# The Gram in four parts of one bank, with a fourth of the first layer ahead of each

## Chip, cores and metric

The kernel runs on 1 core of one Trainium2 chip. The metric is device time in microseconds (us) of one execution. Three timed executions of the kernel before gave a median of 392.1 us (390.24 to 394.14).

## What is computed

A recommendation tower (DLRM style) over 2,048 samples. Cut to what matters:

```python
e = stack([tbl_t[ids[:, t]] for t in range(26)], axis=1)       # 2048 x 26 x 128, float32
combined = concatenate([dense[:, None, :], e], axis=1)         # 27 slots of 128 each
inter = einsum('bfd,bgd->bfg', combined, combined)             # the Gram of the slots, per sample
z = concatenate([dense, inter[:, iu, ju]], axis=1)             # pairs f < g: 351
h = concatenate([z, dense], axis=1)                            # 607
h = maximum(h @ W_top1 + b_top1, 0)                            # 607 -> 512, the first layer
h = maximum(h @ W_top2 + b_top2, 0)                            # 512 -> 256, the second layer
y = h @ W_top3                                                 # 256 -> 1
```

## The kernel before

**Steps.** The samples go in 8 steps (numbered 0 to 7 here) of 256 samples, two tiles of 128 each; every engine runs a loop over the steps, with the first or last step partly written out on some. The work on a step is spread over three: a step's rows are fetched, its Gram made at its end, and its pairs, first layer and second layer follow in the next step and the one after, between the fetches of later steps.

**What one step does on PE, in order.** Ten small tables (the "one-hot" ones) are looked up by matmul: `unit(b, u)` (L633) multiplies the table's high and low half by a one-hot matrix that DVE has made (L506), 16 matmuls for a unit and 20 for the last, `unit(b, 9)`, whose table is larger; ACT copies the result into `emb_t` (L360). The other 16 tables are gathered by POOL with indirect DMAs (L296), 32 in a step, and turned on PE (`transposes`, L652). Between them stand, for the step before, `turn` (the Gram's columns turned, L679), `turn_pairs` (L688 to L696), and `second` (second layer, L750) for the step before that. At the step's end come, for the step before, `first` (L704), the first layer, and then this step's Gram, `gram_products` (L655).

**The first layer** is 48 matmuls of 256 columns: 4 blocks k of the input (k = 3 is the dense part, k = 0 to 2 the pairs), 4 blocks n of the output, 3 products each of split float32 halves. The outputs n = 0, 1 lie in PSUM bank `work_ps` 0 and n = 2, 3 in bank 1. Before the change `first(b, 0)` does 24 matmuls for n = 0, 1 ahead of `unit(b, 9)` and `first(b, 1)` the 24 for n = 2, 3 (with a few that end bank 0) behind it. Each stands in a branch `If(b > 0)`.

**The Gram** is 64 small products (32 by 26 outputs, one for each sample) in each of four parts (i, u): tile i, half u. Each product is two weight loads and two matmuls in the trace. A part fills one bank, and ACT copies it out with `take_gram` (L381, semaphore `gram_moved`). The banks of the four parts are 2, 0, 2, 1 (`GRAM_BANK`, L70). Part (0, 1) in bank 0 and part (1, 1) in bank 1 so wait until the two ReLUs of the first layer have been read out of those banks (`relu_hi` on ACT, L403, then `relu_lo` on DVE, L546, semaphore `h1_lo_made`), and part (1, 0) waits until part (0, 0) has been copied out.

**What sets the order.** It is written out by hand for each engine; the engines meet at semaphores only. DVE makes the one-hot matrices of the units in four buffers, half a unit each, and waits for PE to free one (`onehot_used`). POOL's gathers are paced by `released` (L304): the group (1, 0) of a step starts after the third part of the Gram of the step before (L307), the group (1, 1) after unit 1, and so on. SP loads the ids and the dense part.

Of the kernel before, what the change touches and what calls it, by code (L numbers as in the profile page):

```python
# [47 lines left out]
SPAN = 32  # L48
# [3 lines left out]
SIDE = SLOTS - 1  # L52
# [17 lines left out]
GRAM_BANK = [[2, 0], [2, 1]]  # L70
# [20 lines left out]
def build(nc, dense_t, ids, ids_t, tables, w1, w2, b2, w3, y):  # L91
# [7 lines left out]
    with ctx:  # L99
# [247 lines left out]
        def _(act):  # L347
# [31 lines left out]
            def take_gram(b, i, u):  # L379
                act.wait_ge(gram_ready, b * 4 + (2 * i + u + 1))  # L380
                act.activation(gram[:, :, i, u * HALF_QUADS:(u + 1) * HALF_QUADS],  # L381
                               work_ps[GRAM_BANK[i][u]].rearrange("r (q g) -> r g q", g=SPAN)[:, 0:SIDE, :], ACT.Copy)\
                   .then_inc(gram_moved, 1)
# [65 lines left out]
            with act.Fori(1, STEPS) as b:  # L449
# [22 lines left out]
                relu_hi(b - 1, 0)  # L472
                take_onehot(b, 9)
                relu_hi(b - 1, 1)
                dense_hi(b)
                for i in range(2):
                    for u in range(2):
                        take_gram(b, i, u)
# [9 lines left out]
        def _(dve):  # L488
# [108 lines left out]
            with dve.Fori(1, STEPS) as b:  # L597
# [14 lines left out]
                relu_lo(b - 1, 0)  # L612
                with dve.If(b < LAST):
                    make_table(b + 1, 0)
                relu_lo(b - 1, 1)
                dense_lo(b)
                with dve.If(b < LAST):
                    make_table(b + 1, 1)
# [11 lines left out]
        def _(pe):  # L630
# [24 lines left out]
            def gram_products(b, i, u):  # L655
                if (i, u) == (0, 0):
                    pe.wait_ge(onehot_moved, b * ONE + (ONE + AHEAD))
                if (i, u) == (0, 1):
                    pe.wait_ge(h1_lo_made, b * 2 + (2 * AHEAD - 1))
                if (i, u) == (1, 0):  # L660
                    pe.wait_ge(gram_moved, b * 4 + 1)
                if (i, u) == (1, 1):
                    pe.wait_ge(h1_lo_made, b * 2 + 2 * AHEAD)
                for q in range(HALF_QUADS):
                    for j in range(SHARE):
                        sample = (u * HALF_QUADS + q) * SHARE + j
                        mm = pe.matmul(work_ps[GRAM_BANK[i][u]][j * SPAN:(j + 1) * SPAN, q * SPAN:q * SPAN + SIDE],  # L667
                                       emb_t[:, i, sample, :], emb_t[:, i, sample, 1:SLOTS], start=True, stop=True)
                mm.then_inc(gram_ready, 1)

            def turn(b, n):
                if n == 0:
                    pe.wait_ge(gram_moved, b * 4 + 4)
                if n >= WORK:
                    pe.wait_ge(pairs_act, b * len(TURNS_ACT) + (TURNS_ACT.index(n - WORK) + 1 + AHEAD))
# [28 lines left out]
            def first(b, f):  # L704
                whole = [(3, n) for n in (0, 1)] + [(k, n) for k in range(3) for n in (0, 1)]
                halves = [(k, n) for k in range(2) for n in (2, 3)] + [(k, n) for k in (3, 2) for n in (2, 3)]
                order = (whole, halves)[f]
                if f == 0:
                    pe.wait_ge(dense_lo_made, b + 1)
                    pe.wait_ge(h2_biased, b + 1)  # L710
                for k, n in order:
                    if f == 0 and n == 0 and k in (0, 1):
                        pe.wait_ge(pairs_lo_made, b * 2 + (k + 1 + AHEAD))
                    for w, x in SPLIT_PRODUCTS:
                        mm = pe.matmul(h1_out(n), w1_sb[w][:, k, n * P:(n + 1) * P],  # L715
                                       dense_in[:, x, :] if k == 3 else pairs_in[x][:, k, :],
                                       start=(k, n, w, x) == (*order[0], 0, 0),
                                       stop=(k, n, w, x) == (*order[-1], *SPLIT_PRODUCTS[-1]))
                    if f == 1 and (k, n) in ((1, 3), order[-1]):
# [38 lines left out]
            with pe.Fori(0, STEPS) as b:  # L758
# [28 lines left out]
                with pe.If(b > 0):  # L787
                    first(b - 1, 0)
                unit(b, 9)
                with pe.If(b > 0):  # L790
                    first(b - 1, 1)
                for i in range(2):
                    for u in range(2):
                        gram_products(b, i, u)
# [55 lines left out]
```

## Time and profile before

| What | Value |
|---|---|
| three timed executions, median | 392.1 us (390.24 to 394.14) |
| the profiled execution, its own time | 392.09 us |
| its span, first to last instruction | 390.3 us |
| what lies around the span | 1.8 us |
| PE busy / POOL busy / DVE busy / ACT busy | 89% / 64% / 63% / 38% of the span |
| granted TensorE clock, mean | 0.961 |

The profiled execution is as long as the median, so its rows can be set against the times directly. Busy shares count time in which an instruction is recorded; on PE matmuls overlap, so that the distance from one start to the next tells more than a matmul's own duration.

### The profile page before, as it was taken

The numbers are of one execution on the slowest core, as the hardware profiler recorded it, in microseconds if no ns is written. First come the engines' busy times: TensorE is split into PE (matmuls) and PEld (weight loads), VectorE is DVE, ScalarE is ACT, GpSimd is POOL, SyncE is SP. The second block draws the span as 40 slices with busy tenths as digits, with TensorE's granted clock in tenths as the row PEclk, the third lists the DMA queues.
The fourth block names the chain that finished last, engine by engine and source line by source line (L and its number), as shares of the span: only waits on it lengthen the run. The fifth ranks groups of instructions, "written<-read, shape, count | busy, mean of one in ns | idle before, by whom it ended". The sixth has DMA issues, their size and how long they took to land.

```text
span 390.3 us, 15176 instructions
## 1 busy us (share of the span) xinstructions
PE 348.5 (89%) x6472; PEld 332.0 (85%) x6472; DVE 244.0 (63%) x306; ACT 148.6 (38%) x303; POOL 250.8 (64%) x265
## 2 busy tenths in 40 slices
PE   0477845899989999999999999999999999999995
PEld 0466844799979998999989998999989998999995
DVE  0879943289266784659367766479366846677133
ACT  2366521254335342433335233524235224534321
POOL 6887747767776777577766776677756776670000
PEclk9969858599999999999999999999999999999999
DMA  6998663223232232232322242233222331110000
GB/s 180 243 230 233 197 195 94 57 70 108 82 94 69 81 84 78 81 99 84 82 87 72 78 109 67 79 91 81 82 85 71 91 98 57 44 54 7 0 2 1
DMA packets 20606, 36.04 MB, mean 92 GB/s; under 512 B 7698, under 2 KB 9490, under 8 KB 20596
## 3 DMA queue, kind: packets, MB, share of 16 engines
q1 hardware_dynamic: 12260, 18.84, 17.6%
q0 software_dynamic: 8192, 16.79, 15.5%
q10 hardware_dynamic: 144, 0.26, 0.2%
q8 instruction: 7, 0.11, 0.1%
q14 instruction: 3, 0.02, 0.0%
HBM read 35.87 MB, written 0.01 MB: 92 GB/s over the span
## 4 chain that ended last, share of the span: by engine, by line
PE 82%; POOL 7%; issue 5%; DMA 4%; SPq 1%; DVE 1%; ACT 0%; POOLq 0%
PE oh_ps L641 39%; PE work_ps L667 13%; PE work_ps L715 10%; POOL emb L296 7%; PE tr_ps L652 7%; PE work_ps L750 5%; PE work_ps L679 3%; DMA ids_sb<-ids 3%; DMA emb<-table,ids_sb 1%; PE work_ps L696 1%; PE work_ps L688 1%; PE oh_ps L750 1%; SPq L231 1%; PE work_ps L692 1%; PE oh_ps L738 1%
## 5 line engine op out<-in xcount | busy, mean ns | idle before, releaser
L296 POOL DMA_INDIRECT emb<-table,ids_sb x256 | 249.9, 976 | 99.8 <-issue 68.9
L506 DVE TENSOR_TENSOR onehot<-ids_b,rows_ps 125x1024 fp32r<-125x1024 int32 (+1 forms) x160 | 190.8, 1242 | 30.1 <-PE oh_ps L641 29.0
L641 PE MATMUL oh_ps<-onehot,hi 125*128 125x256 f32 x656 | 174.8, 302 | 15.1 <-DVE onehot L506 11.7
L641 PE MATMUL oh_ps<-onehot,lo 125*128 125x256 f32 x656 | 167.7, 291 | 0.0
L641 PEld LDWEIGHTS oh_ps<-onehot,hi 125*128 125x128 f32 x656 | 130.7, 199 | 20.4 <-DVE onehot L506 14.9
L641 PEld LDWEIGHTS oh_ps<-onehot,lo 125*128 125x128 f32 x656 | 131.1, 200 | 0.0
L360 ACT ACTIVATE emb_t<-oh_ps 128x256 f32<-128x256 f32 x80 | 51.2, 642 | 109.2 <-PE oh_ps L641 109.2
L667 PE MATMUL work_ps<-emb_t 128*32 128x26 f32 x4096 | 52.3, 196 | 9.0 <-issue 5.1
L667 PEld LDWEIGHTS work_ps<-emb_t 128*32 128x32 f32 x4096 | 45.4, 111 | 16.3 <-issue 11.8
L652 PE MATMUL tr_ps<-ident,emb 128*128 128x128 f32 x256 | 35.7, 282 | 13.5 <-DMA emb<-table,ids_sb 12.6
L376 ACT ACTIVATE emb_t<-tr_ps 128x512 f32<-128x512 f32 x64 | 43.4, 745 | 6.4 <-PE tr_ps L652 6.4
L652 PEld LDWEIGHTS tr_ps<-ident,emb 128*128 128x128 f32 x256 | 30.0, 146 | 14.8 <-issue 7.9
L546 DVE SCALAR_TENSOR_TENSOR top_in<-work_ps,top_in 128x512 fp32r<-128x512 f32 x14 | 9.6, 689 | 48.1 <-ACT top_in L403 48.1
L715 PE MATMUL work_ps<-top_in,w_hi 128*128 128x256 f32 x168 | 33.4, 282 | 0.0
L381 ACT ACTIVATE gram<-work_ps 128x416 f32<-128x416 f32 x32 | 16.6, 518 | 42.7 <-PE work_ps L667 42.7
L715 PEld LDWEIGHTS work_ps<-top_in,w_hi 128*128 128x128 f32 x168 | 27.4, 190 | 0.0
L403 ACT ACTIVATE top_in<-work_ps 128x512 fp32r<-128x512 f32 x14 | 8.4, 597 | 42.2 <-PE work_ps L715 42.2
L715 PE MATMUL work_ps<-top_in,w_lo 128*128 128x256 f32 x84 | 23.6, 281 | 0.0
L750 PE MATMUL work_ps<-w_hi,top_in 128*128 128x256 f32 x112 | 21.3, 283 | 0.7 <-DVE top_in L546 0.7
L530 DVE COPY pairs<-work_ps 128x40 f32<-128x40 f32 (+4 forms) x40 | 6.6, 216 | 20.5 <-PE work_ps L679 20.5
L750 PEld LDWEIGHTS work_ps<-w_hi,top_in 128*128 128x128 f32 x112 | 17.9, 190 | 0.9 <-DVE top_in L546 0.9
L715 PEld LDWEIGHTS work_ps<-top_in,w_lo 128*128 128x128 f32 x84 | 16.0, 190 | 0.0
(77 smaller groups left out, 230.5 us busy)
## 6 DMA issues: line engine op xcount, KB each, us to landing
ids_b<-ids_t SPq DMA_DIRECT2D x39, 256.0 KB, 3.3
emb<-table,ids_sb POOLq DMA_INDIRECT x256, 2.5
emb_t<-table SPq DMA_DIRECT2D x3, 448.0 KB
dense_sb<-dense_t SPq DMA_DIRECT2D x8, 128.0 KB
emb<-table SPq DMA_DIRECT2D x2, 448.0 KB
gram<-table SPq DMA_DIRECT2D x2, 448.0 KB
pairs<-table SPq DMA_DIRECT2D x2, 448.0 KB
gram<-w SPq DMA_DIRECT2D x1, 768.0 KB, 4.7
```

Of the source, the lines that this page charges most:

```text
L296: pool.indirect_dma_start(emb[:, i, s, :], None, tables[t], bass.IndirectOffsetOnAxis(ap=ids_sb[:, i, t:t + 1], axis=0),).then_inc(gathere ...
L360: act.activation(emb_t[:, :, :, FIRST_ONEHOT + u], oh_ps[u % 2][:, 0, :].rearrange("d (t p) -> d t p", t=2), ACT.Copy)\
L376: act.activation(emb_t[:, i, :, 1 + GROUP * g:1 + GROUP * (g + 1)], tr_ps[g % 2][:, :, :].rearrange("d f p -> d p f"), ACT.Copy).then_inc( ...
L381: act.activation(gram[:, :, i, u * HALF_QUADS:(u + 1) * HALF_QUADS], work_ps[GRAM_BANK[i][u]].rearrange("r (q g) -> r g q", g=SPAN)[:, 0:S ...
L506: dve.tensor_tensor(onehot[:, n % ONEHOT_BUFFERS, 0:h, :], ids_b[0:CHUNK_ROWS, u, :].unsqueeze(1).to_broadcast([CHUNK_ROWS, h, PAIR]), row ...
L546: dve.scalar_tensor_tensor(lo_part, (h1_last[f] if last else work_ps[H1_BANK[f]]).rearrange("p (a n) -> p a n", a=2), 0.0, hi_part.bitcast ...
L641: mm = pe.matmul(oh_ps[u % 2][:, 0, :], part[:, CHUNK_BASE[u] + chunk, :], onehot[:, (HALVES * u + s) % ONEHOT_BUFFERS, c, :], start=chunk ...
L652: t = pe.transpose(tr_ps[g % 2][:, k, :], emb[:, i, s, :], ident[:, :])
L667: mm = pe.matmul(work_ps[GRAM_BANK[i][u]][j * SPAN:(j + 1) * SPAN, q * SPAN:q * SPAN + SIDE], emb_t[:, i, sample, :], emb_t[:, i, sample, ...
L679: t = pe.transpose(work_ps[TURN_BANK[n]][:, k * P:(k + 1) * P], gram[:, 2 * m:2 * m + 2, :, :].rearrange("f a t q -> f (a t q)"), ident[:, :])
L715: mm = pe.matmul(h1_out(n), w1_sb[w][:, k, n * P:(n + 1) * P], dense_in[:, x, :] if k == 3 else pairs_in[x][:, k, :], start=(k, n, w, x) = ...
L750: mm = pe.matmul((h2_last if last else work_ps[H2_BANK])[:, t * H2:(t + 1) * H2], h1_in[x][k][:, t * P:(t + 1) * P], w2_sb[w][:, k, :], st ...
```

## The change

All four parts of the Gram go to bank 2, so that each but the first waits for the copy of the one before. The first layer is cut by k into four fourths of 12 matmuls (all four n of one k), in the order k = 3, 0, 1, 2, and one fourth stands ahead of each part of the Gram; `unit(b, 9)` follows the transposes directly. Both ReLUs come behind the last fourth: on ACT between the copies of the third and the fourth part, on DVE behind the one-hot matrices of the next step's units 0 and 1. The copy of the dense part (`dense_hi`, then `dense_lo`) comes last. The wait for `h1_lo_made` moves from the Gram to `turn(b, 0)`.

```diff
-GRAM_BANK = [[2, 0], [2, 1]]
+GRAM_BANK = 2
...
@@ ACT, in the loop
                 take_slots(b, 1, 3)
-                relu_hi(b - 1, 0)
                 take_onehot(b, 9)
-                relu_hi(b - 1, 1)
+                take_gram(b, 0, 0)
+                take_gram(b, 0, 1)
+                take_gram(b, 1, 0)
+                for f in range(2):
+                    relu_hi(b - 1, f)
+                take_gram(b, 1, 1)
                 dense_hi(b)
-                for i in range(2):
-                    for u in range(2):
-                        take_gram(b, i, u)
...
@@ DVE, in the loop
                 make_table(b, 9)
-                relu_lo(b - 1, 0)
                 with dve.If(b < LAST):
                     make_table(b + 1, 0)
-                relu_lo(b - 1, 1)
+                    make_table(b + 1, 1)
+                for f in range(2):
+                    relu_lo(b - 1, f)
                 dense_lo(b)
-                with dve.If(b < LAST):
-                    make_table(b + 1, 1)
...
@@ PE, gram_products(b, i, u)
-                if (i, u) == (0, 1):
-                    pe.wait_ge(h1_lo_made, b * 2 + (2 * AHEAD - 1))
-                if (i, u) == (1, 0):
-                    pe.wait_ge(gram_moved, b * 4 + 1)
-                if (i, u) == (1, 1):
-                    pe.wait_ge(h1_lo_made, b * 2 + 2 * AHEAD)
+                else:
+                    pe.wait_ge(gram_moved, b * 4 + (2 * i + u))
...
@@ PE, turn(b, n)
                 if n == 0:
                     pe.wait_ge(gram_moved, b * 4 + 4)
+                    pe.wait_ge(h1_lo_made, b * 2 + 2 * AHEAD)
...
@@ PE, the first layer
-            def first(b, f):
+            def first(b, k):
+                if k == 3:
                     pe.wait_ge(dense_lo_made, b + 1)
                     pe.wait_ge(h2_biased, b + 1)
+                    pe.wait_ge(pairs_lo_made, b * 2 + (2 + AHEAD))
+                for n in range(N1):
...
@@ PE, in the loop
                 transposes(b, 1, 3)
-                with pe.If(b > 0):
-                    first(b - 1, 0)
                 unit(b, 9)
-                with pe.If(b > 0):
-                    first(b - 1, 1)
-                for i in range(2):
-                    for u in range(2):
-                        gram_products(b, i, u)
+                for q, k in enumerate((3, 0, 1, 2)):
+                    with pe.If(b > 0):
+                        first(b - 1, k)
+                    gram_products(b, q // 2, q % 2)
```

On PE, at the end of the loop body, the order before was this: the last matmul of the first layer (L715), the end of its branch, then the four parts of the Gram (L667), the loop's end (L758) and, behind the loop, the second layer (L750).

```order
L715 MATMUL work_ps<-top_in,w_hi 128x256
L790 UNCONDITIONAL_BRANCH
L657 REGISTER_ALU
L667 MATMUL work_ps<-emb_t 32x26 [waits onehot_moved]
L667 MATMUL work_ps<-emb_t 32x26 x63
L659 ISA
L667 MATMUL work_ps<-emb_t 32x26 [waits h1_lo_made]
L667 MATMUL work_ps<-emb_t 32x26 x63
L661 ISA
L667 MATMUL work_ps<-emb_t 32x26 [waits gram_moved]
L667 MATMUL work_ps<-emb_t 32x26 x63
```

The same place now, from the first part of the Gram (L663 in the new numbering) to the second, with one fourth of the first layer (L708) in its branch (L782) between them; the same follows twice more.

```order
L663 MATMUL work_ps<-emb_t 32x26 [waits onehot_moved]
L663 MATMUL work_ps<-emb_t 32x26 x63
L782 COMPARE_AND_BRANCH
L708 MATMUL work_ps<-top_in,w_hi 128x256
...
L708 MATMUL work_ps<-top_in,w_hi 128x256
L782 UNCONDITIONAL_BRANCH
L659 ISA
L663 MATMUL work_ps<-emb_t 32x26 [waits gram_moved]
L663 MATMUL work_ps<-emb_t 32x26 x63
```

Between two parts of the Gram there was one sequencer instruction; now there are two branch instructions, twelve large matmuls and the wait for ACT's copy.

On ACT, in the same stretch of the loop body (L360 copies a unit, L403 is a ReLU, L372 the dense copy, L381 a part of the Gram; - is the order before, + the order now):

```order
-L403 ACTIVATE top_in<-work_ps 128x2x256 [waits h1_ready]
 L359 REGISTER_ALU
 L360 ACTIVATE emb_t<-oh_ps 128x256 [waits onehot_used]
-L403 ACTIVATE top_in<-work_ps 128x2x256 [waits h1_ready]
-L372 ACTIVATE dense_in<-dense_sb 128x256
...
 L380 REGISTER_ALU
 L381 ACTIVATE gram<-work_ps 128x26x16 [waits gram_ready]
+L403 ACTIVATE top_in<-work_ps 128x2x256 [waits h1_ready] x2
 L380 REGISTER_ALU
 L381 ACTIVATE gram<-work_ps 128x26x16 [waits gram_ready]
+L372 ACTIVATE dense_in<-dense_sb 128x256
```

The two ReLUs have moved behind three of the four copies of the Gram, and the dense copy behind all of them.

## Rows read from the trace of the kernel before

**Rows 1.** The page: busy time by engine (part 1), the chain by engine (part 4).

```profile
PE 348.5 (89%) x6472; PEld 332.0 (85%) x6472; DVE 244.0 (63%) x306; ACT 148.6 (38%) x303; POOL 250.8 (64%) x265
...
PE 82%; POOL 7%; issue 5%; DMA 4%; SPq 1%; DVE 1%; ACT 0%; POOLq 0%
```

**Rows 2.** Timeline of PE in step 7: start us, us, engine line op, names, xcount, [idle].

```profile
366.11 0.28 PE L715 MATMUL work_ps<-top_in,w_lo 128*128 128x256 f32 x1
366.22 0.28 PE L715 MATMUL work_ps<-top_in,w_hi 128*128 128x256 f32 x1
366.43 4.66 PE L667 MATMUL work_ps<-emb_t 128*32 128x26 f32 x512
371.06 0.38 PE L750 MATMUL oh_ps<-w_hi,top_in 128*128 128x256 f32 x1
371.27 0.28 PE L750 MATMUL oh_ps<-w_lo,top_in 128*128 128x256 f32 x1
```

**Rows 3.** Timeline of PE: the whole Gram in steps 1, 2, 3 and 6.

```profile
107.91 8.22 PE L667 MATMUL work_ps<-emb_t 128*32 128x26 f32 x512
...
152.07 6.99 PE L667 MATMUL work_ps<-emb_t 128*32 128x26 f32 x512
...
194.98 6.95 PE L667 MATMUL work_ps<-emb_t 128*32 128x26 f32 x512
202.15 0.38 PE L641 MATMUL oh_ps<-onehot,hi 125*128 125x256 f32 x1 [0.22 <-issue]
...
323.58 6.92 PE L667 MATMUL work_ps<-emb_t 128*32 128x26 f32 x512
```

**Rows 4.** Timeline of PE's weight loads, the Gram of step 3.

```profile
194.98 1.24 PEld L667 LDWEIGHTS work_ps<-emb_t 128*32 128x32 f32 x106
...
196.40 0.33 PEld L667 LDWEIGHTS work_ps<-emb_t 128*32 128x32 f32 x22 [0.18 <-issue]
...
196.89 0.60 PEld L667 LDWEIGHTS work_ps<-emb_t 128*32 128x32 f32 x54 [0.17 <-issue]
```

**Rows 5.** Timeline of POOL: one gather in step 1, three about the Grams since.

```profile
115.10 0.94 POOL L296 DMA_INDIRECT emb<-table,ids_sb  x1 [0.30 <-issue]
...
201.46 0.94 POOL L296 DMA_INDIRECT emb<-table,ids_sb  x1 [1.77 <-PE work_ps L667]
...
207.92 0.94 POOL L296 DMA_INDIRECT emb<-table,ids_sb  x1 [1.77 <-PE oh_ps L641]
...
241.64 0.94 POOL L296 DMA_INDIRECT emb<-table,ids_sb  x1 [0.30 <-issue]
```

**Rows 6.** Timeline of ACT: a copy of the Gram in step 3, two in step 7.

```profile
199.51 0.52 ACT L381 ACTIVATE gram<-work_ps 128x416 f32<-128x416 f32 x1 [1.82 <-PE work_ps L667]
...
370.01 0.52 ACT L381 ACTIVATE gram<-work_ps 128x416 f32<-128x416 f32 x1 [0.61 <-PE work_ps L667]
371.13 0.52 ACT L381 ACTIVATE gram<-work_ps 128x416 f32<-128x416 f32 x1 [0.60 <-PE work_ps L667]
```

**Rows 7.** Timeline of PE, the Gram of step 0.

```profile
61.02 2.12 PE L667 MATMUL work_ps<-emb_t 128*32 128x26 f32 x155 [0.70 <-ACT emb_t L360]
64.78 1.81 PE L667 MATMUL work_ps<-emb_t 128*32 128x26 f32 x127 [1.64 <-issue]
68.62 2.15 PE L667 MATMUL work_ps<-emb_t 128*32 128x26 f32 x128 [2.02 <-issue]
72.18 1.81 PE L667 MATMUL work_ps<-emb_t 128*32 128x26 f32 x102 [1.40 <-issue]
```

**Rows 8.** Timelines of DVE and PE about the last two units of step 4.

```profile
203.40 2.35 DVE L506 TENSOR_TENSOR onehot<-ids_b,rows_ps 125x1024 fp32r<-125x1024 int32 x2 [2.95 <-PE oh_ps L641]
...
225.34 5.14 DVE L506 TENSOR_TENSOR onehot<-ids_b,rows_ps 125x1024 fp32r<-125x1024 int32 x4
...
229.59 0.37 PE L715 MATMUL work_ps<-dense_in,w_hi 128*128 128x256 f32 x1
```

More of the change, by code:

```diff
@@ L381, in take_gram @@
                 act.activation(gram[:, :, i, u * HALF_QUADS:(u + 1) * HALF_QUADS],
-                               work_ps[GRAM_BANK[i][u]].rearrange("r (q g) -> r g q", g=SPAN)[:, 0:SIDE, :], ACT.Copy)\
+                               work_ps[GRAM_BANK].rearrange("r (q g) -> r g q", g=SPAN)[:, 0:SIDE, :], ACT.Copy)\
                    .then_inc(gram_moved, 1)
@@ L666, in gram_products @@
                         sample = (u * HALF_QUADS + q) * SHARE + j
-                        mm = pe.matmul(work_ps[GRAM_BANK[i][u]][j * SPAN:(j + 1) * SPAN, q * SPAN:q * SPAN + SIDE],
+                        mm = pe.matmul(work_ps[GRAM_BANK][j * SPAN:(j + 1) * SPAN, q * SPAN:q * SPAN + SIDE],
                                        emb_t[:, i, sample, :], emb_t[:, i, sample, 1:SLOTS], start=True, stop=True)
@@ L702, in h1_out @@
                 return bank[:, (n % 2) * PAIR:(n % 2 + 1) * PAIR]
-            def first(b, f):
[L705 to L708, printed above, removed]
+            def first(b, k):
+                if k == 3:
                     pe.wait_ge(dense_lo_made, b + 1)
                     pe.wait_ge(h2_biased, b + 1)
-                for k, n in order:
-                    if f == 0 and n == 0 and k in (0, 1):
-                        pe.wait_ge(pairs_lo_made, b * 2 + (k + 1 + AHEAD))
+                    pe.wait_ge(pairs_lo_made, b * 2 + (2 + AHEAD))
+                for n in range(N1):
                     for w, x in SPLIT_PRODUCTS:
@@ L716, in first @@
                                        dense_in[:, x, :] if k == 3 else pairs_in[x][:, k, :],
-                                       start=(k, n, w, x) == (*order[0], 0, 0),
-                                       stop=(k, n, w, x) == (*order[-1], *SPLIT_PRODUCTS[-1]))
-                    if f == 1 and (k, n) in ((1, 3), order[-1]):
+                                       start=k == 3 and n % 2 == 0 and (w, x) == (0, 0),
+                                       stop=k == 2 and n % 2 == 1 and (w, x) == SPLIT_PRODUCTS[-1])
+                    if k == 2 and n % 2 == 1:
                         mm.then_inc(h1_ready, 1)
```

## The prediction

> **What bounds the kernel now.** I read the page first, its busy times and its chain: PE is busy 89% of the span, POOL 64%, and 82% of the chain that ended last is PE, 7% POOL [rows 1]. Then I read the timeline of PE over one step after another. From step 2 on a step repeats itself: the Gram starts at 194.98 in step 3 and at 323.58 in step 6 [rows 3], three steps later, so a step takes (323.58 - 194.98) / 3 = 42.87 us, in which PE hardly ever waits for another engine. The change moves PE's work at the end of each step, so what counts is how PE's instructions follow one another there, and only then who waits for whom. I therefore read that place at close range: PE in step 7, where nothing is gathered any more [rows 2], PE and its weight loads in the steps before [rows 3, 4], POOL beside them [rows 5], ACT's copies [rows 6], and step 0, which has no first layer [rows 7].
>
> The Gram is a stream of 512 matmuls, each with its weight load. In step 7 it takes 4.66 us in one run; its last matmul (some 0.19 us long) starts at about 370.90, so 4.47 us from first start to last, or 1.1 us a part, as ACT's copies 1.12 us apart confirm [rows 2, 6]. In steps 1, 2, 3 and 6 the same work takes 8.22, 6.99, 6.95 and 6.92 us, from first to last start 8.03, 6.80, 6.76 and 6.73 (steps 4 and 5 lie between those of 3 and 6) [rows 3]. The difference is the gathers. In step 1 POOL issues one every 0.94 + 0.30 = 1.24 us throughout; from step 3 on it stands still for 1.77 us in the second half of the Gram, since it waits for the third part [rows 5]. While POOL gathers, the weight loads come with gaps of 0.17 to 0.18 us for which no releaser is shown [rows 4]. The first part of step 3 (106 + 22 loads) lasts from 194.98 to 196.73, or 1.64 us from first to last start; it begins with PE's queue filled during the slow large matmuls ahead of it. In step 1 the other three parts must average (8.03 - 1.64) / 3 = 2.13 us, the small pauses between parts included.
>
> **The change part by part.**
>
> *The number of matmuls* stays: 48 large ones and 512 small ones in a step. What changes is how often the stream goes from one kind to the other, and what is in PE's queue when a part begins.
>
> *Handovers.* From small to large: the last small matmul of step 7 starts at 370.90 and the first of L750 at 371.06, 0.16 us later, with the end of the loop between; the next follows after 0.21 us in place of the 0.12 us that large matmuls are normally apart, which is 0.09 more [rows 2]. From large to small: 366.22 to 366.43, 0.21 in place of 0.12, again 0.09 more [rows 2]. One fourth put between two parts therefore costs 0.16 + 0.09 + 0.09 = 0.34 us over its twelve spacings. There are three such insertions in each of steps 1 to 7 (the fourth ahead of the first part stands where the old second half stood): 3 x 0.34 = 1.0 us a step. What I don't see is the handover with a branch that is not taken, under gathers. The loop's way back, a taken branch under gathers, takes 0.41 us (from 201.74 to 202.15, [rows 3]); the lower bound is nothing, if the queue still holds work. I take 0.16, the nearest row, and keep 0 and 0.41 for the range: -3.4 and +5.3 us over 21 handovers.
>
> *The parts themselves.* Each now begins behind a fourth of 1.4 us of large matmuls, in which the queue can fill. So I give each part the 1.64 us of the first part: 4 x 1.64 = 6.56 us a step under gathers. The bounds are 1.1 us (no gathers, step 7) and 2.13 us (mid-stream in step 1).
>
> *Does the pause of POOL still help?* It won't fall into the Gram. POOL's last 28 gathers of a step start at unit 1 (207.92) and are through at 242.58 [rows 5]. Now the third part ends at about 242.1: unit 9 runs from 229.6 to 232.0, where `first` starts now [rows 8], then three times a fourth, a part and their handovers, 3 x 3.4 us. So when POOL gets there, its release has come or comes within half a microsecond, it gathers on, and the fourth part (some 243.8 to 245.5) runs under gathers too. The pause before part 4 moves to POOL's next wait, the one for unit 1 [rows 5], where it helps nobody. That is why I count all four parts at 1.64.
>
> *Sum for the Gram.* A step now costs 6.56 + 1.0 = 7.56 us in place of 6.76. Step 1: 7.56 - 8.03 = -0.5. Step 2: +0.8. Steps 3 to 6: +0.8 each, +3.2. Step 7, without gathers: 4 x 1.1 + 1.0 - 4.47 = +0.9. Together -0.5 + 0.8 + 3.2 + 0.9 = +4.4 us.
>
> *The waits for the copies (one bank).* Each of parts 2 to 4 waits for ACT. In step 7 the copy starts 371.13 - 370.90 = 0.23 us behind the last small matmul; at worst, under gathers, about 0.9 us (199.51 against an end of part two near 198.6). It takes 0.52 [rows 6]. So 0.75 to 1.4 us, against a cover of 0.16 + 1.4 + 0.2 = 1.8 us between two parts. Nothing is exposed, with 0.4 us to spare at worst; were the fourth not there, each wait would cost 0.8 us or more. The ReLUs stand on ACT behind the third copy, so they can't delay it; the fourth copy may come 0.3 us later, and nobody waits for it before `turn(b, 0)`, three units on.
>
> *Step 0* has no first layer, so there the waits stand bare, about 1.0 us three times. But PE stops there anyway for 1.64, 2.02 and 1.40 us without a releaser, 64.78 - 61.02 = 3.8 us apart [rows 7]. They look like code loading in the loop's first pass. They would run on under the wait: after part 1 (end 62.7) the copy is done by 63.9, and PE resumes at 64.78 anyway. Cost 0; up to +3.2 if they don't overlap.
>
> *A rule against the change.* Above, the trace shows copies that hide behind 1.8 us of other PE work. The Trainium skill's page "Perfetto Trace Analysis", section "Optimizing Tensor Performance", wants independent matmul groups to rotate through PSUM banks, so that the evacuation of one overlaps the next group. By that rule the one bank costs time wherever no other group stands between, which is step 0 alone: the rival of +3.2 us below.
>
> *The branches.* The row with a loop end shows 0.16 us. "Advanced Engine Details and Errata", section "Control Flow Timing", gives some 108 ns for a compare-and-branch; by that figure a handover would be near 0.11, and the sum (estimate) about 3.3 us in place of 4.4. The sum stays by the row.
>
> *What moves on DVE and SP.* Unit 9 starts 2.9 us earlier, at 229.6. Its one-hot matrices are the last two of the four that run from 225.34 to 230.48 [rows 8]; the second half is needed at about 230.9. That is 0.4 us to spare: no wait. `dense_lo` comes later, behind the copy of part 4; it ends some 1.8 us after the Gram, and DVE's next one-hot starts 1.66 us after it today (201.74 to 203.40) [rows 3, 8]; it slips by 0.2 us and is absorbed, since DVE waits for PE there. The dense load is issued about 5 us later and is needed some 6 us into the step; about 1 us is left. Cost 0. At the end, `second` waits for the ReLUs, which are done about 1.7 us after the last fourth, behind part 4 (1.1 us) and the first six matmuls: 0.
>
> Sum: 392.1 + 4.4 = 396.5 us. The profiled execution took 392.09 us, as the median does, so nothing is to be shifted.
>
> **The rivals.**
>
> *The fourths soak up the gathers' stalls: faster.* If the gaps under gathers are a lack of instructions, the slow fourths could hide nearly all of them, and parts would run at 1.1 to 1.3 us. For it: large matmuls show no gap at all beside gathers. Against it: a part that starts with a full queue takes 1.64 us today. At 1.25 us a part, 24 parts save 24 x 0.39 = 9.4 us: 387 us. It turns the sign below 1.64 - 4.4 / 24 = 1.46 us a part.
>
> *Handovers cost less.* If the queue still holds small matmuls while the branch is read, or POOL's pause still falls into part 4 in half of the steps, the sum drops by 1.5 to 2.5 us: 394.3 us, within 1%.
>
> *Handovers cost as the loop's way back*, 0.41 us: +5.3, 401.8 us. For it: it is the only row with a branch under gathers. Against it: that branch is taken, and these are not.
>
> *The one bank is exposed in step 0*, the rule above: +3.2, 399.7 us.
>
> *The change doesn't act as meant, since unit 9 comes too early for DVE*: the 0.4 us to spare are used up, say 0.3 us late in each of 7 steps: +2, 398.5 us.
>
> **How the numbers follow.** Forecast as worked out (394.9 to 398.5): 0.43. Handovers cheaper: 0.22. Handovers dear: 0.12. Bank exposed in step 0: 0.09. Unit 9 late: 0.04. Stalls soaked up: 0.10. A measurement of this kernel can tell about 1%, 3.9 us, from no change. Slower by over 1%: three quarters of the forecast's own range (0.32) and the three dearer cases (0.25), 0.57. Faster by over 1%: 0.08, most of the soaking case. The rest, 0.35, is within 1%. The range runs from 392.0 to 401.5: it takes in the cheap handovers and nearly the dear ones, and leaves out the soaking case.
>
> **What would show it.** Right: parts of the Gram of 1.6 to 1.7 us in steps 1 to 6 and 1.1 in step 7; small to large near 0.16 us; no wait of PE on ACT's copy (L381) except in step 0; POOL without its 1.77 us pause at the Gram and with a longer one at unit 1; a step of 43.6 us; step 1 shorter than before. Wrong: parts under 1.46 us, copies that PE waits for in steps 1 to 7, or handovers beyond 0.3 us.

## The result and the profile after

The changed kernel takes 396.2 us (median of 10 runs, 395.63 to 398.49), the kernel before 392.1 us in the same rounds (10 runs, 390.24 to 394.14): a ratio of 1.011 [1.0085, 1.0132], slower by 4.1 us. The profiled execution of after took 397.17 us with a span of 395.4, some 1 us above its median, so its sums come out a little high.

The page after, its busy times, its chain and the group of the Gram (L663; before L667; us busy, mean ns of one, idle before), against [rows 1]:

```profile
PE 352.8 (89%) x6472; PEld 332.4 (84%) x6472; DVE 245.0 (62%) x306; ACT 149.4 (38%) x303; POOL 252.5 (64%) x265
PE 82%; POOL 7%; issue 4%; DMA 4%; SPq 1%; ACT 1%; DVE 1%; POOLq 0%; ACTq 0%
L663 PE MATMUL work_ps<-emb_t 128*32 128x26 f32 x4096 | 54.7, 195 | 9.0 <-issue 3.5
```

The page hardly moves: the chain is PE as before, and the only sign is 4.3 us more of PE's busy time with the same 6,472 matmuls. The loss has to be read where the stream changes kind.

The timeline of PE after (start us, us, engine line op, names, xcount, [idle]): most of the Gram of step 0, then the first and last part of step 1 with the first unit of the next step, the start of step 4's first unit, the whole Gram of step 4 with one of its three inserted fourths in full, and the last part of step 7; against [rows 2, 3, 7].

```profile
61.45 1.73 PE L663 MATMUL work_ps<-emb_t 128*32 128x26 f32 x128 [0.71 <-ACT emb_t L360]
64.19 0.74 PE L663 MATMUL work_ps<-emb_t 128*32 128x26 f32 x51 [1.01 <-ACT gram L381]
...
66.87 0.54 PE L663 MATMUL work_ps<-emb_t 128*32 128x26 f32 x38 [0.61 <-ACT gram L381]
69.82 1.49 PE L663 MATMUL work_ps<-emb_t 128*32 128x26 f32 x90 [2.42 <-issue]
...
104.61 1.90 PE L663 MATMUL work_ps<-emb_t 128*32 128x26 f32 x128
...
114.83 2.04 PE L663 MATMUL work_ps<-emb_t 128*32 128x26 f32 x128
116.85 0.38 PE L641 MATMUL oh_ps<-onehot,hi 125*128 125x256 f32 x1
...
204.07 0.38 PE L641 MATMUL oh_ps<-onehot,hi 125*128 125x256 f32 x1 [0.22 <-issue]
...
235.51 1.84 PE L663 MATMUL work_ps<-emb_t 128*32 128x26 f32 x128
237.28 0.39 PE L708 MATMUL work_ps<-top_in,w_hi 128*128 128x256 f32 x1
237.50 0.28 PE L708 MATMUL work_ps<-top_in,w_lo 128*128 128x256 f32 x1
...
238.70 0.28 PE L708 MATMUL work_ps<-top_in,w_hi 128*128 128x256 f32 x1
238.91 1.82 PE L663 MATMUL work_ps<-emb_t 128*32 128x26 f32 x128
...
242.29 1.81 PE L663 MATMUL work_ps<-emb_t 128*32 128x26 f32 x128
...
245.66 1.84 PE L663 MATMUL work_ps<-emb_t 128*32 128x26 f32 x128
247.71 0.38 PE L641 MATMUL oh_ps<-onehot,hi 125*128 125x256 f32 x1 [0.22 <-issue]
...
374.88 1.29 PE L663 MATMUL work_ps<-emb_t 128*32 128x26 f32 x128
376.13 0.38 PE L743 MATMUL oh_ps<-w_hi,top_in 128*128 128x256 f32 x1
```

A small matmul is recorded with some 0.19 us, so the first part of step 4 lasts from 235.51 to 235.51 + 1.84 - 0.19 = 237.16 from first to last start: 1.65 us. Then 0.12 us pass to the first large matmul, 0.22 to the next, 0.12 for each further one, and 0.21 (238.70 to 238.91) back to the small ones. From the last small matmul of one part to the first of the next it is 238.91 - 237.16 = 1.75 us, of which 12 x 0.119 are the fourth itself: a handover costs 0.32 us. From 204.07 to 247.71 it is one step, 43.64 us in place of 42.87. In step 7 each part takes 1.29 - 0.19 = 1.10 us, about a quarter of the 4.47 us that the Gram of that step took before.

With both kernels' positions of the first matmul behind the Gram, the steps compare so (the starts of before are from its timeline; step 3 starts its successor at 202.15 in [rows 3], step 7 at 371.06 in [rows 2]):

| End of step | before | after | change within the step |
|---|---|---|---|
| 0 | 74.15 | 75.34 | +1.2 (0.43 of it ahead of the Gram) |
| 1 | 116.40 | 116.85 | -0.74 (-0.21 of it ahead of the Gram) |
| 2 | 159.27 | 160.45 | +0.73 |
| 3 | 202.15 | 204.07 | +0.74 |
| 4 to 6 | 330.72 | 334.93 | +2.3, or 0.76 each |
| 7 | 371.06 | 376.13 | +0.86 |

Steps 1 to 7 make +3.9 us, the head and step 0 another +1.2 in this execution.

Step 1 needs care. Its first unit runs at a granted clock of 0.50 (1.2 GHz), its matmuls 0.21 us apart, until about 77.45 before and 78.1 after, which is 3.3 us into the step before and 2.8 us after. From the first matmul of unit 0 to the first of unit 1 it is 4.26 us before (74.15 to 78.41) and 4.03 after (75.34 to 79.37). This difference of -0.23 us is the clock's; the Gram's own share of the step's change is -0.53 us.

The timeline of POOL after (as above), the gather behind the third part of step 3 and the first one of the next group, against [rows 5]:

```profile
201.67 0.94 POOL L296 DMA_INDIRECT emb<-table,ids_sb  x1 [0.78 <-issue]
...
209.85 0.94 POOL L296 DMA_INDIRECT emb<-table,ids_sb  x1 [3.49 <-PE oh_ps L641]
```

POOL's stop at the Gram has shrunk from 1.77 to 0.78 us (0.30 is the usual distance), and the one at unit 1 has grown from 1.77 to 3.49. The first three of ACT's four copies of step 4, from its timeline, against [rows 6]:

```profile
238.02 0.52 ACT L381 ACTIVATE gram<-work_ps 128x416 f32<-128x416 f32 x1 [3.17 <-PE work_ps L663]
240.77 0.52 ACT L381 ACTIVATE gram<-work_ps 128x416 f32<-128x416 f32 x1 [2.24 <-PE work_ps L663]
244.44 0.52 ACT L381 ACTIVATE gram<-work_ps 128x416 f32<-128x416 f32 x1 [3.15 <-PE work_ps L663]
```

They end at 238.54, 241.29 and 244.96; the next parts start at 238.91, 242.29 and 245.66. So 0.37 us is the least that was left in this step; over steps 1 to 7 the least was 0.36. The waits of PE after (us in total, times, longest) name ACT's copy three times, all in step 0:

```profile
PE work_ps L663 <- ACT gram L381: 2.2, 3, 1.0
```

### The profile page after: what moved, and what is told of

Its sections match the earlier page's. It is cut to its first block, busy times and chain, and to the rows that moved or that the text cites. A ratio compares the mean times of both kernels' runs of the same rounds, so it can differ in the third digit from the quotient of the medians.

```text
span 395.4 us, 15185 instructions
## 1 busy us (share of the span) xinstructions
PE 352.8 (89%) x6472; PEld 332.4 (84%) x6472; DVE 245.0 (62%) x306; ACT 149.4 (38%) x303; POOL 252.5 (64%) x265
## 4 chain that ended last, share of the span: by engine, by line
PE 82%; POOL 7%; issue 4%; DMA 4%; SPq 1%; ACT 1%; DVE 1%; POOLq 0%; ACTq 0%
PE oh_ps L641 38%; PE work_ps L663 13%; PE work_ps L708 11%; POOL emb L296 7%; PE tr_ps L652 6%; PE work_ps L743 5%; PE work_ps L676 3%; DMA ids_sb<-ids 2%; DMA emb<-table,ids_sb 1%; PE work_ps L693 1%; PE work_ps L685 1%; SPq L231 1%; PE oh_ps L743 1%; PE work_ps L689 1%; PE oh_ps L731 1%
## 5 line engine op out<-in xcount | busy, mean ns | idle before, releaser
L360 ACT ACTIVATE emb_t<-oh_ps 128x256 f32<-128x256 f32 x80 | 51.1, 641 | 117.5 <-PE oh_ps L641 117.4
L663 PE MATMUL work_ps<-emb_t 128*32 128x26 f32 x4096 | 54.7, 195 | 9.0 <-issue 3.5
L663 PEld LDWEIGHTS work_ps<-emb_t 128*32 128x32 f32 x4096 | 45.6, 110 | 18.9 <-issue 8.7
L652 PE MATMUL tr_ps<-ident,emb 128*128 128x128 f32 x256 | 35.8, 282 | 13.9 <-DMA emb<-table,ids_sb 13.9
L376 ACT ACTIVATE emb_t<-tr_ps 128x512 f32<-128x512 f32 x64 | 43.6, 748 | 7.0 <-PE tr_ps L652 7.0
L381 ACT ACTIVATE gram<-work_ps 128x416 f32<-128x416 f32 x32 | 16.6, 517 | 78.0 <-PE work_ps L663 74.6
L708 PE MATMUL work_ps<-top_in,w_hi 128*128 128x256 f32 x168 | 35.6, 295 | 0.0
L708 PEld LDWEIGHTS work_ps<-top_in,w_hi 128*128 128x128 f32 x168 | 27.4, 190 | 0.8
L708 PE MATMUL work_ps<-top_in,w_lo 128*128 128x256 f32 x84 | 23.7, 282 | 0.0
L708 PEld LDWEIGHTS work_ps<-top_in,w_lo 128*128 128x128 f32 x84 | 16.0, 190 | 0.0
L743 PE MATMUL work_ps<-w_lo,top_in 128*128 128x256 f32 x56 | 15.8, 282 | 0.0
```

Source lines behind the costliest of these rows:

```text
L360: act.activation(emb_t[:, :, :, FIRST_ONEHOT + u], oh_ps[u % 2][:, 0, :].rearrange("d (t p) -> d t p", t=2), ACT.Copy)\
L376: act.activation(emb_t[:, i, :, 1 + GROUP * g:1 + GROUP * (g + 1)], tr_ps[g % 2][:, :, :].rearrange("d f p -> d p f"), ACT.Copy).then_inc( ...
L652: t = pe.transpose(tr_ps[g % 2][:, k, :], emb[:, i, s, :], ident[:, :])
L663: mm = pe.matmul(work_ps[GRAM_BANK][j * SPAN:(j + 1) * SPAN, q * SPAN:q * SPAN + SIDE], emb_t[:, i, sample, :], emb_t[:, i, sample, 1:SLOT ...
L743: mm = pe.matmul((h2_last if last else work_ps[H2_BANK])[:, t * H2:(t + 1) * H2], h1_in[x][k][:, t * P:(t + 1) * P], w2_sb[w][:, k, :], st ...
```

## The experiments

My theory: of the change's parts only the insertions cost (handovers, and POOL's pause that no longer falls into the Gram); the one bank and the later ReLUs cost nothing. The rivals: the bank's waits cost, branches cost, or gathers' stalls could be soaked up by cutting finer.

**The one bank without the fourths.** The kernel before with all parts in bank 2, each waiting for the copy (the waits for `h1_lo_made` move to `turn(b, 0)`, as in the change):

```diff
-GRAM_BANK = [[2, 0], [2, 1]]
+GRAM_BANK = [[2, 2], [2, 2]]
...
+                else:
+                    pe.wait_ge(gram_moved, b * 4 + (2 * i + u))
```

> The kernel before, with all four parts of the Gram in bank 2 and each waiting for the copy of the one before, but no fourth of the first layer between them. Theory (the fourths cover the copies: 0.23 to 0.87 us until ACT starts, 0.52 for the copy, against 1.75 us of cover): without cover each of three waits shows, 0.8 to 1.4 us each, so 2 to 3.5 us more a step; some of it is given back because POOL goes on gathering while PE waits. 392.1 + 8 x 2 to 3 = 408 to 416 us. Rival (ACT's copy is early enough in any case): 392 to 394 us.

Measured: 406.9 us (404.02 to 407.01, 4 runs), 1.037 [1.0337, 1.041]. Timeline of PE, the Gram of step 4, and the waits of PE:

```profile
243.78 1.84 PE L663 MATMUL work_ps<-emb_t 128*32 128x26 f32 x128
246.53 1.90 PE L663 MATMUL work_ps<-emb_t 128*32 128x26 f32 x128 [0.92 <-ACT gram L381]
249.06 1.29 PE L663 MATMUL work_ps<-emb_t 128*32 128x26 f32 x128 [0.63 <-ACT gram L381]
250.96 1.97 PE L663 MATMUL work_ps<-emb_t 128*32 128x26 f32 x128 [0.61 <-ACT gram L381]
```

```profile
PE work_ps L663 <- ACT gram L381: 16.1, 24, 1.0
```

The parts stand 1.10, 0.82 and 0.80 us apart (last start to first start), 2.7 us a step, and the copies are waited for 24 times. In the changed kernel all of that lies behind the fourths. The step grew by 2.2 us, less than 2.7: with the pauses between them the parts ran faster (the third in 1.10). With steps 1 and 2, which grew by only 0.5 and 1.4 us, that is why the time stayed just under the range that I had given.

**Other banks for parts two and four**, in the changed kernel (the two spare `oh_ps` banks; the waits for the copy go, except part three's, and units 0 and 1 of the next step wait for the copies out of their banks instead):

```diff
+        def gram_bank(i, u):
+            return oh_ps[i][:, :, :].rearrange("p a n -> p (a n)") if u else work_ps[GRAM_BANK]
...
+                if (i, u) == (1, 0):
+                    pe.wait_ge(gram_moved, b * 2 + 1)
```

> The changed kernel, with the second and fourth part of the Gram in the two banks of the unit results, which are free by then, so that no part waits for the copy of the part right before it. Theory (the one bank costs nothing in steps 1 to 7, and some 0.8 us at most in step 0): 395.5 to 396.5 us, parts and handovers as after (1.6 to 1.66 and 0.12 us). Rival (the single bank is what made the kernel slower): back to 392 us.

Measured: 397.2 us (396.82 to 397.91, 4 runs), 1.0156 [1.0129, 1.0182]; not faster than the changed kernel, and 0.7 us above the range I had given. Timeline of PE, step 3:

```profile
197.71 1.81 PE L670 MATMUL work_ps<-emb_t 128*32 128x26 f32 x128
201.08 1.83 PE L670 MATMUL oh_ps<-emb_t 128*32 128x26 f32 x128
203.23 0.38 PE L648 MATMUL oh_ps<-onehot,hi 125*128 125x256 f32 x1 [0.32 <-issue]
```

Parts of 1.62 us, 1.75 apart, as with one bank; the loop's way back takes 0.51 us in place of 0.41, which the two added waits would explain; over seven steps that is the 0.7 us. Together with the run before: the waits for the copy are worth 2.2 us a step bare and nothing behind a fourth. The Trainium skill's "Perfetto Trace Analysis", section "Optimizing Tensor Performance", has independent matmul groups rotate through PSUM banks so that evacuation overlaps the next group; the first run agrees with it, and the second, set beside the changed kernel, shows that a fourth of other work gave the same cover without a second bank.

**POOL waits for all four parts**, in the changed kernel:

```diff
-                    pool.wait_ge(gram_ready, b * 4 - 1)
+                    pool.wait_ge(gram_ready, b * 4)
```

> The changed kernel, but POOL's first gather group of the next tile waits for all four parts of the Gram instead of three. Theory (the lost pause of the gathers is part of the price): POOL now stands still from about 0.3 us after the start of part four to its end, which then takes 1.2 to 1.3 us in place of 1.64, 0.35 to 0.4 us less in each of steps 2 to 6: about 2 us less, 394.2 us. POOL's wait at unit 1 becomes shorter by as much. Rival (the speed of a part has nothing to do with POOL at that moment): 396.2 us.

Measured: 394.0 us (392.41 to 394.7, 7 runs), 1.0058 [1.0036, 1.008]. Timelines of PE and of POOL, the end of the Gram of step 5:

```profile
287.83 1.29 PE L663 MATMUL work_ps<-emb_t 128*32 128x26 f32 x128
289.35 0.38 PE L641 MATMUL oh_ps<-onehot,hi 125*128 125x256 f32 x1 [0.23 <-issue]
```

```profile
285.75 0.94 POOL L296 DMA_INDIRECT emb<-table,ids_sb  x1 [0.30 <-issue]
290.02 0.94 POOL L296 DMA_INDIRECT emb<-table,ids_sb  x1 [3.33 <-PE work_ps L663]
```

With POOL still from 286.69 to 290.02 the fourth part takes 1.10 us in place of 1.64. One wait of POOL, moved by one part, so returns some 2 us (2.2 by the medians, 2.0 by the ratios to the kernel before, 2.5 by the lengths of the steps): the lost pause is about half of the loss.

**The same for the kernel before**, with the wait for unit 1 dropped as well:

```diff
-                    pool.wait_ge(gram_ready, b * 4 - 1)
+                    pool.wait_ge(gram_ready, b * 4)
...
-                else:
+                elif (i, g) != (1, 1):
```

> The kernel before, with all of POOL's slack put into the Gram: the group (1, 0) waits for all four parts, and the group (1, 1) follows at once instead of waiting for unit 1 of the next step. Theory: POOL stands still 2.9 us at the Gram in place of 1.77, of which 1.1 to 1.3 us fall into part four, which saves 0.4 to 0.6 us a step in steps 2 to 6, 389.5 to 390.5 us, faster than both kernels. Rival (the later gathers hold up the transposes, or their earlier ones disturb the units): 392 us or more.

Measured: 390.8 us (388.37 to 393.23, 12 runs), 0.9959 [0.9936, 0.9983]: a little faster than the kernel before. A step takes 42.6 us, against 43.07 in the run above. Both have POOL's long pause in part four; what is left between them, some 0.5 us a step, is the net price of three insertions. A part of it is again POOL's: here the pause lasts from 284.12 to 286.97 in step 5 and takes in the last 1.8 us of the Gram, in the run above only part four, 1.1 us, and the fourth ahead of it.

**Without the gathers of steps 1 to 7**, both kernels. POOL's `gather` then only signals, so that the gathered rows of these steps are left out:

```diff
+            def gather(i, g, really=False):
+                if not really:
+                    pool.sem_inc(skipped[i][g], 1)
+                    return
```

> The kernel before without any gather after step 0's (POOL only raises a semaphore in place of each group; the rows of later steps are stale, so the sixteen gathered tables are left out of steps 1 to 7). Theory (the gathers make the Gram slow): the Gram takes 4.47 us from first to last start in every one of steps 1 to 7, as in step 7 before; steps 1 to 6 are shorter by 3.6, 2.3, 2.3, 2.3, 2.3 and 2.3 us, about 15 us, so 377 us (some us less if the first steps waited for gathers). Rival (something else in steps 1 to 6, such as the ids or the loads of SP): the Gram stays at 6.7 us, 390 us.

> The changed kernel without any gather after step 0's, as the run beside it. Theory: parts of 1.1 us, handovers as in step 7 after, so every step from 1 to 7 is 0.87 us longer than in the kernel before without gathers, +6.1 us between the two, where with gathers it is +4.1: 383 us. Rival (the added price is an effect of the gathers): no difference between the two.

Measured: 376.4 us (374.71 to 377.2, 4 runs; 0.9584 [0.9555, 0.9614]) without the change and 383.0 us (382.18 to 384.59, 4 runs; 0.9775 [0.9743, 0.9807]) with it, 6.7 apart. Timelines of PE, step 3, first without the change, then with it:

```profile
188.98 4.66 PE L678 MATMUL work_ps<-emb_t 128*32 128x26 f32 x512
```

```profile
188.93 1.29 PE L674 MATMUL work_ps<-emb_t 128*32 128x26 f32 x128
191.76 1.29 PE L674 MATMUL work_ps<-emb_t 128*32 128x26 f32 x128
```

Here every step is like step 7: 4.47 us for the Gram before, parts of 1.10 us standing 1.73 apart after, and a step that is 41.4 in place of 40.54 us, +0.86. This is the handover alone, 3 x 0.29. With gathers the change costs 0.76 a step, the lost pause included, and in the Gram of step 1 it gains 0.5, so beside gathers the fourths do give something back. It also sizes the gathers: a Gram of step 1 takes 8.03 us with about 6.4 gathers beside it [rows 3, 5] and 4.47 without, so (8.03 - 4.47) / 6.4 = 0.56 us for each gather.

**No branches.** Step 0 of PE written out, and the loop from step 1 on without the branches around the fourths:

```diff
-            with pe.Fori(0, STEPS) as b:
+            def step(b, later):
...
+            step(0, False)
+            with pe.Fori(1, STEPS) as b:
+                step(b, True)
```

> The changed kernel with PE's step 0 written out, so that the loop from step 1 on has no branch around the fourths. PE's program is nearly twice as long, so the first steps are slower from loading it; what counts is the length of a step from 3 on. Theory (the handover's price is the switch between small and large matmuls, not the branch): 43.6 us a step as after, or up to 0.1 less; small to large stays at 0.12 us. Rival (the branches cost): 3 x 0.1 us or more off a step, 43.3 us or less.

Measured: one run of 451.1 us, whose length says nothing on branches. Timeline of PE, step 4:

```profile
262.79 0.26 PE L663 MATMUL work_ps<-emb_t 128*32 128x26 f32 x8 [0.33 <-issue]
262.99 0.39 PE L708 MATMUL work_ps<-top_in,w_hi 128*128 128x256 f32 x1
...
264.61 1.57 PE L663 MATMUL work_ps<-emb_t 128*32 128x26 f32 x108
...
279.80 0.57 PE L641 MATMUL oh_ps<-onehot,hi 125*128 125x256 f32 x1 [4.98 <-issue]
```

And the queue of its instruction loads on the page, which has 7 packets and 0.11 MB in the changed kernel:

```profile
q8 instruction: 67, 1.10, 1.1%
```

PE's code is loaded anew in each pass, with a stop of 5 us at the loop's way back. What can be read is the distance between parts: 264.61 - (262.79 + 0.26 - 0.19) = 1.75 us, and 0.13 + 0.21 at its two ends, the same as with branches; in step 6, where two parts ran without a stop, it is 1.76 and 1.74. The handover is no price of the branch. "Advanced Engine Details and Errata" of the Trainium skill, section "Control Flow Timing", has some 108 ns for a compare-and-branch; by these distances nothing of it reaches the matmuls here.

**Eighths.** Each fourth cut in two, one half ahead of each half part:

```diff
-                    with pe.If(b > 0):
-                        first(b - 1, k)
-                    gram_products(b, q // 2, q % 2)
+                    for h in range(2):
+                        with pe.If(b > 0):
+                            first(b - 1, k, h)
+                        gram_products(b, q // 2, q % 2, h)
```

> The changed kernel cut finer: eight eighths of the first layer (6 matmuls each), each ahead of half a part of the Gram. Theory Q (a part under gathers is slow because the stream of instructions comes slower, and starts fast because the queue is full): a half part behind six large matmuls runs nearly at 0.55 us instead of 0.82, so the Gram's halves sum to 4.5 to 5 us instead of 6.5, and four more handovers of 0.33 us add 1.3 to 1.4: a step is 0.1 to 0.7 us shorter, 391.5 to 395.5 us. Rival T (gathers stop PE for fixed times whatever is queued): the halves sum to 6.5 us as now, the handovers add 1.35 us a step: 396.2 + 7 x 1.35 = 405.6 us.

Measured: 399.4 us (398.92 to 401.17, 5 runs), 1.0223 [1.0197, 1.0248], between the two theories. Timeline of PE, step 5, the first three of eight half parts:

```profile
277.85 0.91 PE L665 MATMUL work_ps<-emb_t 128*32 128x26 f32 x64
279.60 0.75 PE L665 MATMUL work_ps<-emb_t 128*32 128x26 f32 x64
281.52 0.95 PE L665 MATMUL work_ps<-emb_t 128*32 128x26 f32 x64 [0.26 <-ACT gram L381]
```

Two halves now take (0.91 - 0.19) + (0.75 - 0.19) = 1.28 us (the other pairs of this step 1.32 to 1.36) where a part took 1.64, so short parts do meet less of the gathers' stall. But each of four more insertions costs its handover, and six matmuls no longer cover the copy: PE waits 0.26 us for ACT once a step. The step grows by 0.5 us over the changed kernel's.

**All fourths ahead of the Gram**, everything else as in the changed kernel (ReLUs on ACT behind them, parts two and four in the spare banks):

```diff
+                with pe.If(b > 0):
+                    for k in (3, 0, 1, 2):
                         first(b - 1, k)
-                    gram_products(b, q // 2, q % 2)
+                for i in range(2):
+                    for u in range(2):
+                        gram_products(b, i, u)
```

> As the run with two spare banks, but all four fourths in one row ahead of the whole Gram: unit 9, ReLUs behind the last fourth and the DVE order stay as in the changed kernel, only the insertions between the parts are gone (0 in place of 3). Theory (the price is in the insertions and in POOL's lost pause): the Gram takes 6.7 to 6.8 us in steps 3 to 6 again, a step is 42.9 to 43.0 us long (the run with spare banks has 0.1 us more at the loop's end): 392 to 393 us. Rival (the earlier unit 9, the later ReLUs or DVE's order cost part of the 4 us): 394 to 396 us.

Measured: 391.7 us (389.64 to 393.19, 12 runs), 0.9988 [0.9966, 1.001]: the time of the kernel before. So unit 9's earlier place, DVE's order, the later ReLUs and the dense copy cost nothing; the insertions with their effect on POOL are the whole price. Its timeline of PE, step 3, part two of the Gram:

```profile
197.41 1.86 PE L669 MATMUL oh_ps<-emb_t 128*32 128x26 f32 x126
```

This part has no fourth ahead of it and POOL gathering beside it, and takes 1.67 us (1.86 - 0.19), as do the third and those of steps 4 to 6 (1.65 to 1.68). In step 1 these two parts take 1.95 and 1.97 us, against 1.63 and 1.65 in the changed kernel. So a fourth ahead of a part shortened it in step 1, and not in the later steps.

**Two fourths at a time**, one insertion of 24 matmuls in the middle of the Gram (banks as in the run above, ReLUs behind ACT's second copy):

```diff
                 for i in range(2):
+                    with pe.If(b > 0):
+                        for k in ((3, 0), (1, 2))[i]:
+                            first(b - 1, k)
                     for u in range(2):
                         gram_products(b, i, u)
```

> As above with one insertion: two fourths ahead of parts one and two, two fourths ahead of parts three and four. Theory: 0.33 us for one insertion, parts one and three at 1.65 us, part two at 1.97, part four at 1.7 to 1.9, since POOL's pause comes to lie in the second pair of fourths and the third part: 0.4 to 0.6 us a step over the run without insertion in steps 2 to 6, 0.33 in step 7, less in step 1: 394 to 395.5 us. Rival (the price goes by the number of insertions alone, 0.33 each): 392.7 + 7 x 0.33 = 395 in the first case and the same 0.33 in every step, steps 3 to 6 included.

Measured: 391.8 us (389.63 to 395.19, 12 runs), 0.9997 [0.9971, 1.0023]. This missed the 394 to 395.5 us that I had given: I had counted one handover and a lost pause. The handover was there, but POOL's pause (1.59 us in its timeline) still fell into the parts behind the insertion, and the third part ran in 1.08 us. None, one and three insertions thus give 391.7, 391.8 and 397.2 us: the price does not go by their number.

**The same with POOL's long pause:**

```diff
-                    pool.wait_ge(gram_ready, b * 4 - 1)
+                    pool.wait_ge(gram_ready, b * 4)
...
-                else:
+                elif (i, g) != (1, 1):
```

> The run with one insertion together with the long pause of POOL (the group (1, 0) waits for all four parts, the group (1, 1) doesn't wait for unit 1). Theory (what is saved is what of the Gram runs beside no gather, and what starts with a full queue): the pause of some 2.9 us covers parts three and four, 1.08 to 1.1 us each, so a step is 0.2 to 0.25 us shorter than with one insertion alone (42.25 to 42.3 us) and the time 390 to 391 us, faster than both kernels. Rival (the pause has no more to give once the third part starts with a full queue): 391.8 us as with one insertion.

Measured: 390.9 us (389.09 to 392.48, 12 runs), 0.9973 [0.9953, 0.9992]. Timelines of PE and POOL, step 5:

```profile
277.75 1.72 PE L670 MATMUL work_ps<-emb_t 128*32 128x26 f32 x128
279.54 2.18 PE L670 MATMUL oh_ps<-emb_t 128*32 128x26 f32 x128
281.66 0.38 PE L715 MATMUL work_ps<-top_in,w_hi 128*128 128x256 f32 x1
...
284.71 1.25 PE L670 MATMUL work_ps<-emb_t 128*32 128x26 f32 x126
...
287.41 0.38 PE L648 MATMUL oh_ps<-onehot,hi 125*128 125x256 f32 x1 [0.32 <-issue]
```

```profile
284.38 0.95 POOL L300 DMA_INDIRECT emb<-table,ids_sb  x1 [0.30 <-issue]
288.00 0.95 POOL L300 DMA_INDIRECT emb<-table,ids_sb  x1 [2.67 <-PE oh_ps L670]
```

Parts one and two take 1.5 and 2.0 us beside the gathers; parts three and four take 1.1 each, though a gather runs from 284.38 to 285.33 beside the third. The step takes 42.5 us, 0.35 under the kernel before, but I had expected 42.25 to 42.3, and with one insertion alone it took 42.5 to 42.8 already. It is faster than before by 0.3%, and not told apart from the kernel before with the long pause alone (0.9959 against 0.9973): POOL's pacing alone gives as much, and nothing shows that the fourths add to it.

The trace tells why that gather did no harm. Weight loads (PEld) of the changed kernel in two stretches of the fourth part of step 3, which starts at 202.02 behind 12 large matmuls (us, busy, loads, granted clock, DMA share, GB/s):

```profile
202.10:202.80 0.70, 0.70 (x94) 1.00 0.00 0
202.80:203.50 0.70, 0.46 (x39) 1.00 0.26 76
```

A gather had started at 201.67, 0.35 us ahead of this part, and the loads still came at full rate: 94 in 0.7 us, as in the third part here (284.80 to 285.50), which also starts 0.33 us behind a gather. The part slows only from 202.8 on, about the next gather's start at 202.92. In the run here POOL stands still by then, and the loads go on at the full rate.

## Why the prediction came out as it did

The time (396.5 against 396.2) agrees, and so do the two main terms, the handovers and the parts; not every reason behind them does. Its steps, one by one:

- **Handovers**, 0.34 us each: measured 0.32. The step into the large matmuls was 0.12 us, less than the 0.16 taken from the end of step 7, but the next was 0.22. They are the same without branches, so "with a branch that is not taken" was no cause for doubt. The runs that leave the gathers out show this term alone: +0.86 a step. The prediction's sign of being wrong, "handovers beyond 0.3 us", can only mean the crossing from small to large, since it prices the whole handover at 0.34.
- **Parts of 1.64 us**: 1.59 to 1.67 in steps 2 to 6, 1.10 in step 7 as counted. In step 1 the ends were dearer (1.71 and 1.85). The reason given, that each part begins with a filled queue, is not borne out in steps 3 to 6: in the run with all fourths ahead, parts two and three, with no fourth before them, take 1.65 to 1.68. That these parts came out at the figure read from the first part of step 3 is in part luck.
- **POOL's pause**: I said that it would be gone, with the release within half a microsecond. It was 0.78 us, 0.48 more than the usual distance, and the fourth part still took 1.65. Waiting for the fourth part brought some 2 us back.
- **The step**: 43.64 us against 43.6. Steps 2 to 6 +0.73 to +0.78 (0.8 expected), step 7 +0.86 (0.9), step 1 -0.74 (-0.5), of which the Gram makes -0.53 and the clock in its first unit -0.23, a term that the prediction did not have. The sum for steps 1 to 7 was +3.9, not +4.4; half of the difference is this clock, and the other half some 0.05 us in each of steps 2 to 6.
- **The waits for the copies in steps 1 to 7**: none, as predicted, with 0.36 us to spare (0.4 "at worst"). That they would be exposed without the fourths held too, at 0.8 to 1.1 us each. The fourth copy was not 0.3 us late: the ReLUs were through before it.
- **Step 0 at zero** did not hold in the profiled execution. PE waits 1.01 + 0.61 + 0.61 us for the copy, and its stops without a releaser (0.25, 2.42 and 0.88 in its timeline) do not all run on under them: the Gram of step 0 took 13.9 us against 13.1. But it varies from run to run, by as much with one bank as without. Measured alike, up to the first matmul behind it, it took 13.4 to 14.0 us in the profiles with one bank (13.5 without gathers, 13.4 with the eighths) and 13.1 to 14.7 in those with more banks (13.6 for the kernel before with the long pause, 13.7 for the changed one with two banks, 14.7 in the last run above). How much of the 0.8 us is the bank's stays open; no profile shows the +3.2.
- **Unit 9, DVE, ReLUs, dense copy at zero**: shown by the run with all fourths ahead, a ratio of 0.9988 to before.

That the time came within 0.3 us is partly luck: the sum over steps 1 to 7 was 0.5 us too high, and the profiled execution has +1.2 us in step 0 and the head, which I had put at nothing. That execution is 0.9 us above its own median, so not all of the 1.2 us belongs to the change.

The rival of fourths that soak up the stalls falls for parts of this size (1.64, never 1.46), though halved parts do run in 1.28. The part behind 24 large matmuls that passed a gather unhurt is no exception: parts behind 12 pass a gather unhurt too when it starts some 0.35 us ahead of them, and what slows them is the next one. What stays open is by what path a gather holds PE up, and why it leaves the large matmuls alone; no run here tells.

## What to carry over

When a stream of very small matmuls is cut by larger ones, price each cut by its two handovers (0.3 us here for 12 matmuls inserted) and set it against the wait that it hides: here it hid 2.2 us a step that only the single bank had made. Then ask which other engine's pause was timed by the stage that now stretches, since half of this loss was POOL gathering on through a part that it used to leave alone. A release that is moved by one part costs nothing to try, and was worth some 2 us.

## What the hardware showed beside

- POOL's indirect gathers held PE's stream of small matmuls up by some 0.56 us each in step 1, with no releaser in the trace and large matmuls 0.12 us apart untouched. Leaving the gathers of seven steps out took 4.2% off the kernel before.
- ACT started its copies 0.23, 0.53 and 0.86 us behind the last small matmul of a part, all three beside gathers, and 0.23 us also in step 7 without them; POOL's next gather came some 1.4 us after the last matmul that released it (245.30 against 243.91).
- The loop body of PE without branches, behind a step 0 written out, was loaded anew in each pass: 67 packets of instruction loads in place of 7, and 5 us a pass.
